# Placing the search batches of a narrow slot ahead of its product with V, in a fused attention and feed-forward kernel

## Chip, cores, metric

One Trainium2 chip, one core. The metric is the device time of one execution in microseconds (us).

## What is computed

x is [4096, 512]. With xn = layernorm(x), the result is x + attention(xn) + ffn(xn).

```python
fused = einsum('btc,fc->btf', xn, W_attn)        # 16 heads, head width 32
# q and k: 24 columns of a standard part and 8 of a low part, scaled per head by w_std, w_rec
scores = einsum('bhqd,bhkd->bhqk', Qf, Kf) / sqrt(32)
probs = softmax(where(causal, scores, -inf))     # T = 4096, causal
out = einsum('bhqk,bhkd->bhqd', probs, V)
attention = einsum('btc,oc->bto', out, W_proj)
# ffn: silu(xn @ fp8(gate_w) * s) * (xn @ fp8(up_w) * s), then @ fp8(down_w) * s
```

## The kernel before

A first phase computes queries, keys, values and the feed-forward part by tiles of 512 tokens and writes q, k and v to scratch in HBM. The second phase does the attention, one head after another, and this is where the change lies.

A head is cut into 72 pairs (`PAIRS`). A pair is two blocks of 128 keys against one tile of 512 queries. Query tile i (0 to 7) has 2i full pairs and then two diagonal pairs: the first 512 + 384 columns wide, the second 256 + 128 = 384 (`width_of`). So the last pair of every query tile, and only this one, is narrower than `QT` = 512. These are the pairs 1, 5, 11, 19, 29, 41, 55 and 71 of a head.

TensorE works in slots, one for each pair. Slot n of head and k = n mod 72 issues, in the order of the program: the first score product of pair n + 1 (`score_step(it, n + 1, 0)`, L1131, two matmuls that write half of the partitions each, and on the diagonal two mask matmuls, L1136), the product of pair n - 3 with V (`product_step`, `PV_LAG` = 3), the second score product of pair n + 1 (`score_step(it, n + 1, 1)`), and in some slots two search batches. ScalarE takes an exponential after each score product (L1375, `exp_step`), and a score product waits (`exp_done`) until the exponential of the score product two before it has left its bank, since there are two banks of scores.

The product with V has two forms. Even pairs use f32 operands (L1160). Odd pairs (`in_halves`) use three 16-bit passes (L1172): the high parts of the probabilities with two parts of V, and their low parts, which GpSimd makes (L1080). All narrow pairs are odd, so a narrow product is three passes over 256 columns in one half of the array and 128 columns in the other.

The search finds, for the next head, each query's largest score, by which the exponentials are shifted. It has 68 batches per head (`BATCHES`): "rows" (two matmuls of 32x128 by 512 columns, L942), "rest" (four of 256 columns, L949) and "diag" (16 small ones, L958 and L963). `batch_slots` puts them two by two into slots whose product is of an odd pair, which are the even slots: slots 68 and 70 of the head before and 0 to 62 of the head itself. In the first head they are packed into slots 4 to 64 with three extra slots (`OPENING_SLOT`). VectorE takes the row maxima of every batch (`dve_search`, L974, L977, L982, L983), in program order with the copies of finished output tiles (L1258) and the shift (L1000).

A batch writes one of two pairs of banks and waits until VectorE has taken the maxima of the batch two before it:

```python
banks = search_ps[:, c % 2 * 2:c % 2 * 2 + 2, :]
...
if c >= 2:
    pe.wait_ge(search_used, base["chunk"] + (c - 1))
```

`search_used` goes up by one for each batch whose maxima are taken. The first batch of a head also waits for its copies of q and k in SBUF (`rep_early`), and batches `LATE_BATCH` and `DIAG_BATCH` for later loads.

Of the kernel before, what the change touches and what calls it, by code (L numbers as in the profile page):

```python
# [24 lines left out]
QT = 512  # L25
# [740 lines left out]
PV_LAG = 3  # L766
# [13 lines left out]
def width_of(n):  # L780
    return sum(st[3] for st in PAIRS[n % NPAIR][1])
# [19 lines left out]
def batches_at(slot, opening=False):  # L801

    return [c for c in range(NBATCH) if (OPENING_SLOT if opening else BATCH_SLOT)[c] == slot]


def searched_in(head, slot):

    return head + (2 if slot >= BEGIN_SLOT else 1)
# [36 lines left out]
def attention_phase(nc, a, keep, scratch, out):  # L845
    with ExitStack() as ctx:  # L846
# [78 lines left out]
        def pe_search(pe, base, c):  # L925
            kind, g, j, y = BATCHES[c]
            b = base["buffer"]
            banks = search_ps[:, c % 2 * 2:c % 2 * 2 + 2, :]
            if c == 0:
                pe.wait_ge(rep_early[b], base["copies"])  # L930
                pe.wait_ge(shift_ready, base["head"])
            if c == LATE_BATCH:
                pe.wait_ge(rep_late[b], base["copies"])
            if c == DIAG_BATCH:
                pe.wait_ge(early_loaded[b], base["loads"])
                pe.wait_ge(late_loaded[b], base["loads"])
            if c >= 2:
                pe.wait_ge(search_used, base["chunk"] + (c - 1))
            if kind == "rows":
                for x in (2 * y, 2 * y + 1):  # L940
                    tile = slice(x * D, (x + 1) * D)
                    mm = nc.tensor.matmul(banks[:, x % 2, :], q_rep[b][tile, g * P:(g + 1) * P],  # L942
                                          k_rep[b][tile, j * QT:(j + 1) * QT], start=True, stop=True)
            elif kind == "rest":
                for a in (0, 1):
                    group = g * HALF_GROUPS + 2 * y + a
                    for x in (2, 3):
                        tile = slice(x * D, (x + 1) * D)
                        mm = nc.tensor.matmul(banks[:, x - 2, a * 2 * P:(a + 1) * 2 * P],  # L949
                                              q_rep[b][tile, group * P:(group + 1) * P],  # L950
                                              k_rep[b][tile, group * QT:group * QT + 2 * P],
                                              start=True, stop=True)
            else:
                for x in range(TB):
                    r, bank, blocks = g * TB + x, x // 2, 1 + x % 2
                    col, width = x % 2 * P, blocks * P
                    for h in HALVES:
                        nc.tensor.matmul(banks[h:h + 2 * D, bank, col:col + width],  # L958
                                         q_sb[b][0:ROWS, r * P + h:r * P + h + 2 * D],
                                         k_sb[b][0:ROWS, (r + 1) * P - width:(r + 1) * P],  # L960
                                         start=True, stop=False)
                    for h in HALVES:
                        mm = nc.tensor.matmul(banks[h:h + 2 * D, bank, col + width - P:col + width],  # L963
                                              keep["ident16"][:, h:h + 2 * D], keep["mask_qk"][:, :],
                                              start=False, stop=True)
            mm.then_inc(search_ready, 1)
# [24 lines left out]
        def pe_turn(pe, base):  # L991
            pe.wait_ge(max_ready, base["head"] + 1)
            nc.tensor.transpose(search[0][0:NB, 0:P], head_max[:, :], keep["ident"][:, :])\
                .then_inc(max_turned, 1)
# [42 lines left out]
        def search_base(it, ahead):  # L1037

            return {"buffer": ahead % 2,
                    "head": it * 2 + ahead,  # L1040
                    "chunk": it * (2 * NBATCH) + (ahead - 1) * NBATCH,

                    "copies": it * COPIES + (ahead + 1) // 2 * COPIES,

                    "loads": it * LOADS + (ahead // 2 + 1) * LOADS,

                    "shifts": it * 16 + ((ahead - 1) // 2 + 1) * 16}
# [66 lines left out]
        def _(pe):  # L1114
# [4 lines left out]
            def score_step(it, n, x):  # L1119

                head, k = divmod(n, NPAIR)
                s, m = head % 2, 2 * n + x
                if k == 0 and x == 0:
                    pe.wait_ge(shift_loaded[s], it * 16 + (head // 2 + 1) * 16)
                if m >= BANKS:
                    pe.wait_ge(exp_done, it * (2 * NIT) + (m + 1 - BANKS))
                i, steps = PAIRS[k]
                j, q0, _, width, diag = steps[x]
                bank = scores[m % BANKS]
                for h in HALVES:  # L1130
                    mm = nc.tensor.matmul(bank[h:h + 2 * D, 0:width],  # L1131
                                          k_sb[s][0:ROWS + 1, j * P + h:j * P + h + 2 * D],
                                          q_sb[s][0:ROWS + 1, i * QT + q0:(i + 1) * QT],
                                          start=True, stop=not diag)
                for h in HALVES if diag else ():
                    mm = nc.tensor.matmul(bank[h:h + 2 * D, 0:P], keep["ident16"][:, h:h + 2 * D],  # L1136
                                          keep["mask_kq"][:, :], start=False, stop=True)
                mm.then_inc(scores_ready, 1)
# [39 lines left out]
            def slot(it, n, last=False, searching=True):  # L1178

                head, k = divmod(n, NPAIR)  # L1180
                ahead = searched_in(head, k)
                base = search_base(it, ahead) if searching and (not last or ahead == 1) else None
                scored = n + 1 < NIT or not last
                if k == LATE_SLOT and head < 2:
                    pe.wait_ge(late_loaded[head], it * LOADS + LOADS)
                if scored:
                    score_step(it, n + 1, 0)
                if n >= PV_LAG:
                    product_step(it, n - PV_LAG)
                if scored:  # L1190
                    score_step(it, n + 1, 1)
                for c in batches_at(k, it == 0 and ahead == 1) if base else ():
                    pe_search(pe, base, c)
                if base and k == END_SLOT + 1:
                    pe_turn(pe, base)
# [14 lines left out]
            for n in range(PV_LAG):  # L1210
                slot(0, n, searching=False)
            pe.wait_ge(filled, 6)
            for it in range(LAST_IT):
                for n in range(PV_LAG, NIT + PV_LAG):
                    slot(it, n)
            for n in range(PV_LAG, NPAIR):
                slot(LAST_IT, n, last=True)
# [396 lines left out]
```

## Time and profile before

| | |
|---|---|
| median of 3 runs | 2712.04 us (2711.25 to 2717.26) |
| profiled execution | 2716.32 us, its span 2714.5 us |
| mean granted TensorE clock | 0.988 |
| TensorE matmul busy | 2553.1 us (94%) |
| VectorE busy | 1787.7 us (66%) |
| ScalarE busy | 1498.7 us (55%) |
| GpSimd busy | 1061.5 us (39%) |
| scores, L1131 | 4608 matmuls, 809.5 us |
| product with V, L1160 and L1172 | 605.5 us, and 351.9 + 230.6 us |
| search rows, L942 | 1680 matmuls, 174.9 us |

Busy times of matmuls overlap, since two or four can run beside each other in parts of the array, and each has a tail: a matmul of 512 columns is shown with 0.38 us, and the next one in the same part starts 0.22 us after it. In the timeline, rows that follow each other without a gap are merged: "0.81 ... x4" is the stretch from the first one's start to the last one's end. PE is TensorE's matmuls, PEld its weight loads, DVE VectorE, ACT ScalarE, POOL GpSimd, SP the queue that issues DMAs.

### The profile page before, as it was taken

How to read it: one execution, taken by the hardware profiler on the slowest of the kernel's cores; microseconds unless marked ns; L12 is line 12 of the kernel's file. 1: busy time of each engine (PE TensorE's matmuls, PEld its weight loads, DVE VectorE, ACT ScalarE, POOL GpSimd, SP SyncE). 2: the span in 40 equal slices, each digit the busy share in tenths (PEclk: the TensorE clock that was granted, in tenths of full speed). 3: DMA queues.
4: the chain of work that ended last, by engine and by line, in shares of the span. 5: the costliest groups of instructions: out<-in, count | busy, mean ns of one | idle time of the engine just before them, and what ended most of it. 6: DMA issues, size and time to landing. Idle time of an engine off the chain costs nothing. (4 is left out here: it accounts for less than half of the span.)

```text
span 2714.5 us, 47802 instructions
## 1 busy us (share of the span) xinstructions
PE 2553.1 (94%) x19401; PEld 1144.9 (42%) x19424; DVE 1787.7 (66%) x2020; ACT 1498.7 (55%) x2705; POOL 1061.5 (39%) x658
## 2 busy tenths in 40 slices
PE   3899999999997899999999999999999999999788
PEld 1344444444443344444444444444444444434233
DVE  6634434444544777878778778778787787785565
ACT  3522222222222567777777777777777777767343
POOL 0000000000003455556556555565565565556453
PEclk9999999999998999999999999999999999999899
DMA  7310110011014221221212212212212112112554
GB/s 273 110 69 20 49 69 31 34 65 47 19 65 83 69 66 49 67 53 53 73 41 59 80 37 61 72 44 67 55 51 72 49 52 81 37 48 88 172 160 149
DMA packets 168581, 192.57 MB, mean 71 GB/s; under 512 B 93580, under 2 KB 112524, under 8 KB 168364
## 3 DMA queue, kind: packets, MB, share of 16 engines
q1 hardware_dynamic: 164016, 177.84, 22.1%
q10 hardware_dynamic: 4348, 11.69, 1.4%
q8 instruction: 153, 2.51, 0.4%
q14 instruction: 64, 0.52, 0.1%
HBM read 113.67 MB, written 75.43 MB: 70 GB/s over the span
## 5 line engine op out<-in xcount | busy, mean ns | idle before, releaser
L1375 ACT ACTIVATE probs<-scores_out 128x512 f32<-128x512 f32 (+3 forms) x2304 | 1229.2, 560 | 544.9 <-PE scores_out L1131 376.6
L1080 POOL TENSOR_TENSOR probs_low<-probs 128x1024 f16<-128x1024 f32 (+1 forms) x576 | 957.5, 1664 | 776.4 <-ACT probs L1375 776.2
L974 DVE TENSOR_REDUCE row_max<-search 128x2 f32<-128x1024 f32 x840 | 988.7, 1220 | 223.3 <-PE search L942 222.9
L1131 PE MATMUL scores_out<-q_sb,k_sb 97*64 97x512 f16 (+3 forms) x4608 | 809.5, 371 | 71.1 <-ACT probs L1375 46.4
L1160 PE MATMUL scores_out<-probs,v_sb 128*64 128x512 f32 (+1 forms) x2304 | 605.5, 584 | 0.0
L1131 PEld LDWEIGHTS scores_out<-q_sb,k_sb 97*64 97x64 f16 x4608 | 272.3, 108 | 659.4 <-ACT probs L1375 488.7
L1172 PE MATMUL scores_out<-probs,v_parts 128*64 128x512 bf16 (+2 forms) x2304 | 351.9, 360 | 0.0
L340 PE MATMUL gate_up_ps<-xt_part,gate_up 128*128 128x512 f16 x1536 | 341.4, 381 | 3.6 <-ACT gate L438 2.2
L1172 PE MATMUL scores_out<-probs_low,v_parts 128*64 128x512 f16 (+2 forms) x1152 | 230.6, 350 | 0.0
L340 PEld LDWEIGHTS gate_up_ps<-xt_part,gate_up 128*128 128x128 bf16 x1536 | 147.7, 98 | 185.1 <-issue 8.5
L606 DVE SCALAR_TENSOR_TENSOR fuse<-gate_up_ps,up_scale,gate 128x512 f32<-128x512 f32 x96 | 72.1, 751 | 190.7 <-PE gate_up_ps L340 182.8
L942 PE MATMUL search<-attn_part,parts 32*128 32x512 f16 x1680 | 174.9, 386 | 16.8 <-DVE row_max L977 7.8
L367 PE MATMUL turn_acc<-down,fuse_part 128*128 128x512 bf16 x745 | 168.0, 379 | 14.8 <-DVE fuse_part L612 14.0
L438 ACT ACTIVATE gate<-gate_up_ps,gu_scale_sb 128x512 f32<-128x512 f32 x96 | 65.8, 687 | 208.2 <-PE gate_up_ps L340 208.2
L1160 PEld LDWEIGHTS scores_out<-probs,v_sb 128*64 128x64 f32 x2304 | 156.6, 138 | 55.0 <-issue 10.1
L321 PE MATMUL turn_acc<-xt_part,w_qk_sb 128*128 128x512 f16 x768 | 169.8, 382 | 7.7 <-DVE qk_part L553 6.2
L1172 PEld LDWEIGHTS scores_out<-probs,v_parts 128*64 128x64 f16 x2304 | 139.2, 110 | 80.4 <-issue 2.3
L264 POOL PARTITION_ALL_REDUCE w_peak<-w_peak x1 | 0.4, 368 | 383.2 <-DVE w_peak L569 383.2
L422 ACT ACTIVATE qk_part<-turn_acc,feat 128x512 f16<-128x512 f32 x64 | 44.0, 687 | 154.6 <-PE turn_acc L321 140.0
L553 DVE SCALAR_TENSOR_TENSOR qk_part<-turn_acc,feat,qk_part 128x512 f16<-128x512 f32 x64 | 48.1, 751 | 113.9 <-ACT qk_part L422 113.9
L321 PEld LDWEIGHTS turn_acc<-xt_part,w_qk_sb 128*128 128x128 f16 x768 | 74.9, 98 | 101.3 <-DVE qk_part L553 9.5
L367 PEld LDWEIGHTS turn_acc<-down,fuse_part 128*128 128x128 f16 x768 | 74.6, 98 | 100.0 <-issue 16.0
(147 smaller groups left out, 1941.5 us busy)
## 6 DMA issues: line engine op xcount, KB each, us to landing
out_scratch<-out_sb SPq DMA_DIRECT2D x120, 256.0 KB
qk_scratch<-qk_part SPq DMA_DIRECT2D x128, 128.0 KB, 2.1
v_scratch<-v_rows SPq DMA_DIRECT2D x32, 512.0 KB, 2.6
v_sb<-v_scratch SPq DMA_DIRECT2D x16, 1024.0 KB, 11.1
attn_part<-qk_scratch SPq DMA_DIRECT2D x30, 512.0 KB
k_sb<-qk_scratch SPq DMA_DIRECT2D x96, 128.0 KB, 2.6
q_sb<-qk_scratch SPq DMA_DIRECT2D x48, 224.0 KB, 3.8
x_sb<-in_x SPq DMA_DIRECT2D x8, 1024.0 KB, 14.7
```

The source lines that it names most:

```text
L321: mm = nc.tensor.matmul(acc[n % 2][:, :], w_qk[:, n // CC, wp, c, f * P:(f + 1) * P], xt_part[:, xp, c, :], **edge)
L340: mm = nc.tensor.matmul(gu[k][i % 2][:, :], gate_up[:, k, c, i * P:(i + 1) * P], xt_part[:, part, c, :], start=(c == 0 and part == 0), sto ...
L367: mm = nc.tensor.matmul(acc[n % 2][:, :], fuse_part[:, part, i, b * P:(b + 1) * P], down[:, i, :], start=(i == 0 and part == 0), stop=(i = ...
L438: nc.scalar.activation(gate[:, i % 2, :], gu[0][i % 2][:, :], ACT.Silu, scale=gu_scale[:, 0, i:i + 1]).then_inc(silu_ready, 1)
L606: nc.vector.scalar_tensor_tensor(out=fuse[:, i % 2, :], in0=gu[1][i % 2][:, :], scalar=up_scale[:, i:i + 1], in1=gate[:, i % 2, :], op0=AL ...
L942: mm = nc.tensor.matmul(banks[:, x % 2, :], q_rep[b][tile, g * P:(g + 1) * P], k_rep[b][tile, j * QT:(j + 1) * QT], start=True, stop=True)
L974: ins = nc.vector.reduce_max(row_max[:, lo:lo + 2, j], banks, AX.X)
L1080: nc.gpsimd.tensor_tensor(probs_low[:, buf, 0:width], probs[:, n % NP_BUF, 0:width], probs_high[:, n % NP_BUF, 0:width, 1], ALU.subtract)\
L1131: mm = nc.tensor.matmul(bank[h:h + 2 * D, 0:width], k_sb[s][0:ROWS + 1, j * P + h:j * P + h + 2 * D], q_sb[s][0:ROWS + 1, i * QT + q0:(i + ...
L1160: mm = nc.tensor.matmul(bank[HALVES[x]:HALVES[x] + 2 * D, q0:QT], v_sb[s][:, j, :], probs[:, n % NP_BUF, col:col + width], start=first_pai ...
L1172: mm = nc.tensor.matmul(bank[HALVES[x]:HALVES[x] + 2 * D, q0:QT], v_parts[s][:, j, at:at + 2 * D], rhs, start=first_pair and part == 0 and ...
L1375: nc.scalar.activation(probs[:, n % NP_BUF, col:col + width], scores[m % BANKS][:, 0:width], ACT.Exp, scale=EXP_SCALE).then_inc(exp_done, 1)
```

## The change

In a slot whose product is narrow, the search batches are issued after the slot's first score product and ahead of its product with V. In all other slots they stay behind the second score product. Slots that have search batches and a narrow product are 2, 4, 8, 14, 22, 32, 44 and 58 of a head (in the opening head the same without 2).

```diff
@@ -1183,13 +1183,17 @@
                 scored = n + 1 < NIT or not last
                 if k == LATE_SLOT and head < 2:
                     pe.wait_ge(late_loaded[head], it * LOADS + LOADS)
+                batches = batches_at(k, it == 0 and ahead == 1) if base else ()
+                narrow = width_of(n - PV_LAG) < QT
                 if scored:
                     score_step(it, n + 1, 0)
+                for c in batches if narrow else ():
+                    pe_search(pe, base, c)
                 if n >= PV_LAG:
                     product_step(it, n - PV_LAG)
                 if scored:
                     score_step(it, n + 1, 1)
-                for c in batches_at(k, it == 0 and ahead == 1) if base else ():
+                for c in () if narrow else batches:
                     pe_search(pe, base, c)
                 if base and k == END_SLOT + 1:
                     pe_turn(pe, base)
```

VectorE's, ScalarE's, GpSimd's and the DMA queues' programs are unchanged, and so is the order of the batches.

## Rows read from the trace of the kernel before

**Rows 1.** Busy time by stretch: us, PE, PEld, DVE, ACT, POOL, clock, DMA share, GB/s.
```profile
857.00:988.00 131.00, 112.66 (x963) 48.41 (x965) 85.03 (x88) 79.00 (x146) 66.70 (x42) 0.92 0.35 81
988.00:1628.00 640.00, 628.03 (x5848) 286.21 (x5846) 503.38 (x518) 467.10 (x873) 370.51 (x223) 1.00 0.21 58
```

**Rows 2.** Line L1000 from 980 to 2370 us: durations, first and last start.
```profile
L1000 DVE TENSOR_SCALAR shift<-search x14: 277/278/280, 982.1 to 2364.7; 32x128 f16<-32x128 f32 x14
```

**Rows 3.** Who waited for whom: us in total, times, longest.
```profile
PEld search L942 <- DVE row_max L974: 76.2, 290, 2.4
```

**Rows 4.** Timeline of slot 14, all engines: start, us, instruction [idle before, releaser].
```profile
1539.99 2.36 DVE L974 TENSOR_REDUCE row_max<-search 128x2 f32<-128x1024 f32 x2 [0.49 <-PE search L942]
...
1540.78 0.81 PE L1131 MATMUL scores_out<-q_sb,k_sb 97*64 97x512 f16 x4
...
1541.22 0.28 PE L1172 MATMUL scores_out<-probs,v_parts 128*64 128x128 bf16 x2
...
1541.42 0.39 PE L1172 MATMUL scores_out<-probs,v_parts 128*64 128x256 bf16 x2
...
1541.65 0.27 PE L1172 MATMUL scores_out<-probs_low,v_parts 128*64 128x256 f16 x1
...
1542.06 0.41 PE L1131 MATMUL scores_out<-q_sb,k_sb 97*64 97x512 f16 x2
1542.39 0.10 PEld L942 LDWEIGHTS search<-attn_part,parts 32*128 32x128 f16 x4 [0.23 <-DVE row_max L974]
1542.40 0.40 PE L942 MATMUL search<-attn_part,parts 32*128 32x512 f16 x4
...
1542.72 0.41 PE L1131 MATMUL scores_out<-q_sb,k_sb 97*64 97x512 f16 x2
...
1543.83 0.60 PE L1131 MATMUL scores_out<-q_sb,k_sb 97*64 97x512 f16 x4
```

**Rows 5.** Timeline of ScalarE in slot 14, in two short windows.
```profile
1541.41 1.08 ACT L1375 ACTIVATE probs<-scores_out 128x512 f32<-128x512 f32 x2 [0.48 <-PE scores_out L1131]
...
1542.51 0.60 ACT L1375 ACTIVATE probs<-scores_out 128x512 f32<-128x512 f32 x1
```

**Rows 6.** Timeline of VectorE: maxima of slots 6, 20 and 56.
```profile
1531.35 2.35 DVE L974 TENSOR_REDUCE row_max<-search 128x2 f32<-128x1024 f32 x2
...
1551.37 2.36 DVE L974 TENSOR_REDUCE row_max<-search 128x2 f32<-128x1024 f32 x2 [0.58 <-PE search L942]
...
1604.99 0.68 DVE L983 TENSOR_REDUCE row_max<-search 128x2 f32<-128x512 f32 x1
```

**Rows 7.** Timeline of TensorE: scores in and after slots 4, 8, 22, 58.
```profile
1527.07 0.27 PE L1131 MATMUL scores_out<-q_sb,k_sb 97*64 97x256 f16 x1
...
1528.37 0.41 PE L1131 MATMUL scores_out<-q_sb,k_sb 97*64 97x512 f16 x2
...
1534.27 0.41 PE L1131 MATMUL scores_out<-q_sb,k_sb 97*64 97x512 f16 x2
...
1554.87 0.41 PE L1131 MATMUL scores_out<-q_sb,k_sb 97*64 97x512 f16 x2
...
1606.24 0.41 PE L1131 MATMUL scores_out<-q_sb,k_sb 97*64 97x512 f16 x2
...
1607.63 0.38 PE L1131 MATMUL scores_out<-q_sb,k_sb 97*64 97x512 f16 x2
```

**Rows 8.** Timeline of TensorE in the opening head: slots 18 and 21.
```profile
900.37 0.61 PE L942 MATMUL search<-attn_part,parts 32*128 32x512 f16 x2 [7.38 <-DVE row_max L977]
...
908.43 0.39 PE L942 MATMUL search<-attn_part,parts 32*128 32x512 f16 x2
909.54 0.39 PE L942 MATMUL search<-attn_part,parts 32*128 32x512 f16 x2 [0.72 <-DVE row_max L974]
909.86 0.41 PE L1131 MATMUL scores_out<-q_sb,k_sb 97*64 97x512 f16 x2
```

**Rows 9.** Timeline of VectorE in the opening head, slot 15.
```profile
898.40 0.69 DVE L1258 COPY out_sb<-scores_out 128x512 f32<-128x512 f32 x1 [8.51 <-DMA out_scratch<-out_sb]
```

## The prediction

> **What bounds the kernel now.** I read the table by stage first. More than half of the time is one repeating stage, the attention over heads 1 to 14, and there TensorE is busy 628 of 640 us at full clock [rows 1]. The shift of each head's maximum comes once per head: 14 of them from 982.1 to 2364.7, so a head takes 1382.6 / 13 = 106.35 us [rows 2]. (Head 14 shares VectorE with the start of the projection and is longer; I count it like the others.) In the list of waits one entry is to be remembered: weight loads of the search wait for the row maxima, 76.2 us in 290 waits [rows 3]. In TensorE's own order the last thing that a search batch waits for is already VectorE.
>
> The timeline of one narrow slot shows how close both are. Take slot 14 of the head that runs from 1521 to 1627 us; names: S0 and S1 are a slot's two score products, D is the end of the row maximum of the previous pair's second batch. Now [rows 4]: four score matmuls from 1540.78 (S1 of slot 13, S0 of slot 14; their last starts at 1540.78 + 0.81 - 0.38 = 1541.21), the narrow product from 1541.22 (its last low pass starts at 1541.65 and streams 256 columns, 0.11, so 1541.76), S1 at 1542.06, search at 1542.40, the next S0 at 1542.72. TensorE stands still 0.30 us between 1541.76 and 1542.06, because S1 needs the exponential that ends at 1541.41 + 0.60 = 1542.01 [rows 5]. All slots whose product is narrow have this hole, 8 per head; wide slots have none, since a wide product streams three passes of 512 columns, 3 x 0.22 us, where the narrow one streams three of 256, 0.34.
>
> **The change, part by part.** No instruction is added or removed; the two batches of 8 slots per head (2, 4, 8, 14, 22, 32, 44, 58) move ahead of the product. The batches issue no DMA, but two waits move with them, and product and S1 are now queued behind these.
>
> *What the hole could give.* If nothing held the batches: search from 1541.21 + 0.32 = 1541.53, product 0.32 later (1541.85), S1 at + 0.34 = 1542.19, next S0 not before its own exponential (the second of two that end at 1541.41 + 1.08 = 1542.49 [rows 5]) + 0.05 = 1542.54 instead of 1542.72: 0.18 gained in that slot. Not the full 0.30, since ScalarE is next in line.
>
> *What holds them.* Batch c waits until the maxima of batch c-2 are done, for they use the same two banks. VectorE needs 2.36 us for a pair, works on the pair of slot 12 from 1539.99, and so D = 1542.35 [rows 4]. The first batch of slot 14 is free (its banks were done halfway, at about 1541.2), the second isn't: today the search's weight loads start at 1542.39, released by VectorE [rows 4]. In its new place the second batch would be ready at about 1541.6 and is held 0.8 us, and now with the product and S1 behind it.
>
> *The sum for slot 14.* Second batch at D + 0.06 = 1542.41. Product at + 0.32 = 1542.73 (the distance from search to the next matmul now, 1542.40 to 1542.72). Narrow product 0.34: three passes of 256 columns, 0.23 for two by 1541.42 to 1541.65 and 0.11 for the third; the 128-column passes go beside them in the other half of the array. S1 at 1543.07. Next S0 at + 0.22 = 1543.29 (two steps back to back differ by 0.60 - 0.38), against 1542.72: 0.57 lost. Then ScalarE: S1's exponential ends 1.05 after S1 (1542.06 to 1542.51 + 0.60), 1544.12; the one behind it 0.48 later, 1544.60; the S0 of slot 16 needs it + 0.05 = 1544.65, and would otherwise stand at 1543.83 + 0.22 + 0.57 = 1544.62. Another 0.03, so **0.60 us lost**. Slots 2, 32 and 44 repeat these rows with the same distances; 32 and 44 lose 0.60 each, slot 2 only 0.57, since its successor is a diagonal slot in which that exponential isn't late.
>
> *The slots that differ* [rows 6, 7]. Slot 4: slot 2 has pushed TensorE back 0.57 and not VectorE, which goes on without a pause after slot 2's D (0.38 ahead of its next S0 as in slot 14, 1524.66) and is done with the next pair at + 2.36, 1527.0; S0 at 1527.07 + 0.57 = 1527.64, search behind its 384 columns (0.16) and the break (0.10) at 1527.90, free. Product at + 0.32 = 1528.22, S1 at 1528.58 (passes of 256, 0.36 here), 0.13 for its 128 columns, next S0 1528.71 against 1528.37 + 0.57: 0.23 gained. Slot 8: D = 1533.70, 0.34 later from the slots ahead and 0.03 earlier since slot 6's maxima no longer start behind a copy: 1534.01; + 0.06 + 0.32 + 0.34 + 0.22 = 1534.95 against 1534.27 + 0.34: 0.34 lost. Slot 22: the conversion of V on ScalarE has delayed TensorE in slot 20, so D = 1551.37 + 2.36 = 1553.73 is early; the chain gives 1554.67 against 1554.87: 0.20 gained, and some 0.04 given back to exponentials, as it comes within 0.02 of them. Slot 58: diagonal batches, whose maxima are short; D = 1604.99 + 0.68 = 1605.67 falls before the second batch's turn. S1 now at 1606.24, S0's last matmul 0.85 before it, search from 1605.61 for 1607.63 - 1606.24 - 0.22 = 1.17, product 0.34, S1, 0.22: 1607.34 against 1607.63, 0.29 gained and by the same count of exponentials 0.06 given back: 0.23.
>
> *Per head:* 0.57 - 0.23 + 0.34 + 3 x 0.60 - 0.16 - 0.23 = **2.09 us lost**, 29.3 us over heads 1 to 14. Head 15 has no search. In the opening head (head 0) seven slots are narrow; what 4, 8 and 14 lose is swallowed by TensorE's wait of 7.38 us in slot 18 [rows 8]. It goes by the clock on the wall: VectorE stands there in front of a copy that waits for a store [rows 9], and the store is queued on SP behind loads that wait for nothing on TensorE. Slots 22, 32, 44 lose 0.60 each and 58 gains about 0.1: 1.7 us. How a held second batch looks stands there already: 908.43, then 909.54 with 0.72 idle for VectorE, then the next score at 909.86, again 0.32 on [rows 8]. Sum: **31.0 us**. The profiled execution has 2716.3 us (span 2714.5 and 1.8 around it) and would have 2747.3; it stood 4.3 above the median, so I forecast 2712.0 + 31.0 = **2743 us**.
>
> *What the trace of before doesn't show:* a product straight after a search. Nearest rows: search to score 0.32 [rows 4], score to score 0.22 without the 0.10 break. I take 0.32, as product and score both use half of the array's columns; 0.22 would take 0.10 x 8 x 14 = 11 us off (2732). Above: 0.43, if one weight load of 0.11 more lies bare, adds 12 us (2755). The narrow product: 0.34 by its columns, at most 0.54 by its whole stretch now (1541.22 to 1541.76), part of which is S0 still running in one half.
>
> The Trainium skill (TensorEngine Tiling (Array Packing), Key Properties) says that a change of tiling mode drains TensorE. The break of 0.10 at either end of a search [rows 4] agrees with it; by that rule the product pays it too, and with no drain the sum would be the 2732.
>
> **Rivals.** (1) *Faster: the second batch isn't held.* Speaks for it: slots 4, 22 and 58, where VectorE is ahead. Against: D of the other slots. Decides from D = 1541.78 on in slot 14, that is 0.57 us earlier than now; below that the slot gains up to 0.18. All eight free: 5 x 0.18 and the three others as above, 1.5 per head, some 23 us: 2689. (2) *No change: the loss is given back* by slack behind it, as the DMA wait does in the opening head. Against: in the steady heads wide slots follow each other without a hole, and nothing there ends at a fixed time. 2712 to 2717. (3) *The narrow product takes its whole 0.54* after a search: 0.20 x 8 x 14 = 22 us more, 2765. (4) *The clock falls.* Eight holes of 0.3 become five of about 0.9 us per head. Speaks for it: the opening stretch, with holes of several us, had a granted clock of 0.92; against: the stretch with 8 holes in each head had 1.00 [rows 1]. At 0.92 each of 14 heads would take 0.08 x 106.35 = 8.5 us more on top, 119 us: 2862. The Trainium skill (TensorE: Matmul & The Clock Gate, A second HAM failure mode: psum-queue depth-cycling) tells of such frequent short idling that toggles the clock; by it this fourth case is the one, and the trace so far doesn't bear it out.
>
> **Numbers.** Chances: forecast 0.85, rival 1 0.03, rival 2 0.03, rival 3 0.07, rival 4 0.02. A measurement of this kernel can tell about 0.2%, 5.4 us, from no change. Range 2732 to 2755: the bounds of the search-to-product step; rivals 3 and 4 and the tails of the forecast lie outside it. Slower 0.94, same 0.03, faster 0.03.
>
> **What would show it.** Right: the head at 108.4 us; in slots 2, 8, 14, 32, 44 a gap of about 0.8 us between the first and the second batch's matmuls, released by VectorE; waits of the search for the maxima up from 76 us by 5 x 14 x 0.8 = some 55; the wait of S1 for ScalarE gone in narrow slots; the product 0.32 after the last search matmul; DVE's pair in the slot after a held one with more idle time ahead. Wrong: both batches of slot 14 together ahead of the product (rival 1), a head still at 106.3 (rival 2), over 0.5 us from the narrow product's first matmul to S1 (rival 3), a granted clock under 0.98 in heads 1 to 13 (rival 4).

## The result, and the profile after

The changed kernel takes 2744.4 us in the median (2741.3 to 2746.4), the kernel before 2714.7 us in the runs beside it: a ratio of 1.0109, with a 95% interval of 1.0096 to 1.0122. It is 29.7 us slower; 31.0 were forecast. Its profiled execution has a span of 2739.5 us, 25.0 above the one of before. The 4.7 between these two differences is the scatter of single executions (those of before lie between 2711.3 and 2717.3 us), so that the medians come within 1.3 us of the forecast is in part luck; the time per head is the sharper measure.

The shift of the maximum comes once per head, so its rows give the time per head, as [rows 2] did. Of the kernel after, first the shifts of heads 1 to 14, then all 16:

```profile
L1000 DVE TENSOR_SCALAR shift<-search x14: 278/279/280, 984.6 to 2392.8; 32x128 f16<-32x128 f32 x14
```
```profile
L1000 DVE TENSOR_SCALAR shift<-search x16: 278/279/280, 851.9 to 2508.2; 32x128 f16<-32x128 f32 x16
```

A steady head takes 1408.2 / 13 = 108.32 us instead of 106.35, 1.97 more. Thirteen of them make 25.6 us, as much as the whole difference of 25.0: the stage that was expected to pay has paid all of it. The rest cancels: the first phase 1.3 us later, the opening head 132.7 us instead of 131.5, head 14 115.4 instead of 115.6, and what comes after the last shift 231.3 instead of 234.2.

Slot 14 in the timeline after, in the same head as in [rows 4] (first start us, then duration; the stretch is 12.86 us later than before), first VectorE's maxima, then TensorE:

```profile
1552.86 4.62 DVE L974 TENSOR_REDUCE row_max<-search 128x2 f32<-128x1024 f32 x4 [0.49 <-PE search L942]
```
```profile
1553.64 0.81 PE L1131 MATMUL scores_out<-q_sb,k_sb 97*64 97x512 f16 x4
...
1554.38 0.39 PE L942 MATMUL search<-attn_part,parts 32*128 32x512 f16 x2
...
1555.27 0.10 PEld L942 LDWEIGHTS search<-attn_part,parts 32*128 32x128 f16 x2 [0.80 <-DVE row_max L974]
1555.27 0.39 PE L942 MATMUL search<-attn_part,parts 32*128 32x512 f16 x2 [0.50 <-DVE row_max L974]
...
1555.59 0.30 PE L1172 MATMUL scores_out<-probs,v_parts 128*64 128x128 bf16 x3
...
1555.79 0.38 PE L1131 MATMUL scores_out<-q_sb,k_sb 97*64 97x512 f16 x1
...
1555.85 0.27 PE L1172 MATMUL scores_out<-probs_low,v_parts 128*64 128x256 f16 x1
1555.96 0.59 PE L1131 MATMUL scores_out<-q_sb,k_sb 97*64 97x512 f16 x3
```

The first batch starts at 1554.38 and the second at 1555.27, 0.89 us later, with 0.80 us idle of the weight loads and 0.50 us idle of the matmuls put down to VectorE's maxima. The first two maxima of the row of four are those of slot 12, and end at 1552.86 + 2.36 = 1555.22, 0.05 ahead of the second batch. The product follows 0.32 us after the second batch, the second score product at 1555.79 in one half of the array and 1555.96 in the other. The list of waits (us in total, times, longest) answers to [rows 3]; first a second row of before, for the rest batches, then the two of after:

```profile
PEld search L949 <- DVE row_max L974: 3.4, 15, 0.2
```
```profile
PEld search L942 <- DVE row_max L974: 117.7, 278, 3.4
...
PEld search L949 <- DVE row_max L974: 16.7, 28, 0.8
```

76.2 + 3.4 = 79.6 us have become 134.4, 54.8 more, where some 55 were forecast. The granted clock stays where it was in [rows 1]:

```profile
988.00:1638.00 650.00, 630.32 (x5828) 289.16 (x5826) 501.23 (x517) 460.86 (x871) 369.65 (x223) 1.00 0.21 57
```

Slot by slot, from the starts of the score products in the two traces of that head, how much later (+) or earlier (-) the kernel after leaves a slot and its successors:

| slots | forecast us | measured us |
|---|---|---|
| 2 | +0.57 | +0.39 |
| 4 | -0.23 | -0.28 |
| 6 | 0 | +0.03 |
| 8 | +0.34 | +0.35 |
| 14, 32, 44, each | +0.60 | +0.64, +0.64, +0.63 |
| 22 | -0.16 | -0.13 |
| 58 | -0.23 | -0.25 |
| 18 and all others | 0 | -0.04 |
| head | +2.09 | +1.97 |

### The profile page after: what moved, and what is told of

It is laid out like the page before. It is cut to its first block and busy times, and to the rows that moved or that the text cites. A ratio compares the mean times of both kernels' runs of the same rounds, so it can differ in the third digit from the quotient of the medians.

```text
span 2739.5 us, 47802 instructions
## 1 busy us (share of the span) xinstructions
PE 2563.7 (94%) x19401; PEld 1156.9 (42%) x19424; DVE 1786.6 (65%) x2020; ACT 1485.4 (54%) x2705; POOL 1059.5 (39%) x658
## 5 line engine op out<-in xcount | busy, mean ns | idle before, releaser
L1379 ACT ACTIVATE probs<-scores_out 128x512 f32<-128x512 f32 (+3 forms) x2304 | 1216.4, 560 | 583.1 <-PE scores_out L1131 427.6
L1131 PE MATMUL scores_out<-q_sb,k_sb 97*64 97x512 f16 (+3 forms) x4608 | 826.6, 370 | 51.2 <-ACT probs L1379 41.9
L1160 PE MATMUL scores_out<-probs,v_sb 128*64 128x512 f32 (+1 forms) x2304 | 619.1, 584 | 0.0
L1131 PEld LDWEIGHTS scores_out<-q_sb,k_sb 97*64 97x64 f16 x4608 | 287.1, 108 | 607.5 <-ACT probs L1379 441.0
L1172 PE MATMUL scores_out<-probs,v_parts 128*64 128x512 bf16 (+2 forms) x2304 | 335.3, 361 | 0.0
L942 PE MATMUL search<-attn_part,parts 32*128 32x512 f16 x1680 | 198.5, 385 | 44.9 <-DVE row_max L974 37.5
L1160 PEld LDWEIGHTS scores_out<-probs,v_sb 128*64 128x64 f32 x2304 | 172.2, 138 | 46.0 <-issue 2.7
L1172 PEld LDWEIGHTS scores_out<-probs,v_parts 128*64 128x64 f16 x2304 | 118.1, 110 | 83.5 <-ACT probs L1379 16.3
L1136 PE MATMUL scores_out<-mask_kq,ident 128*64 128x128 bf16 x1024 | 125.6, 222 | 0.0
L942 PEld LDWEIGHTS search<-attn_part,parts 32*128 32x128 f16 x1680 | 53.9, 91 | 168.5 <-DVE row_max L974 117.7
```

The costliest lines, as they stand in the source:

```text
L1131: mm = nc.tensor.matmul(bank[h:h + 2 * D, 0:width], k_sb[s][0:ROWS + 1, j * P + h:j * P + h + 2 * D], q_sb[s][0:ROWS + 1, i * QT + q0:(i + ...
L1160: mm = nc.tensor.matmul(bank[HALVES[x]:HALVES[x] + 2 * D, q0:QT], v_sb[s][:, j, :], probs[:, n % NP_BUF, col:col + width], start=first_pai ...
L1172: mm = nc.tensor.matmul(bank[HALVES[x]:HALVES[x] + 2 * D, q0:QT], v_parts[s][:, j, at:at + 2 * D], rhs, start=first_pair and part == 0 and ...
L1379: nc.scalar.activation(probs[:, n % NP_BUF, col:col + width], scores[m % BANKS][:, 0:width], ACT.Exp, scale=EXP_SCALE).then_inc(exp_done, 1)
```

## The experiments

All ratios are against the kernel before, run on the same chip. The loops below are those of TensorE's `slot`.

**Only the first batch ahead.** In narrow slots one batch goes ahead of the product, the other stays behind the second score product.

```diff
-                for c in batches if narrow else ():
+                for c in batches[:1] if narrow else ():
                     pe_search(pe, base, c)
...
-                for c in () if narrow else batches:
+                for c in batches[1:] if narrow else batches:
```

> In narrow slots only the first batch of the pair goes ahead of the product; the second stays behind the second score product. Theory (the second batch is held by VectorE's maxima, with product and scores behind it): the first batch's banks are free, so nothing is held. Slot 14: product at 1541.85, second score product 1542.19, second batch 1542.51, next score 1542.83 against 1542.72, 0.11 lost, since two separate batches pay two breaks; slots 2, 4, 8, 22, 32, 44 much the same, slot 58 gains about 0.2. Some 0.6 us per head, +5 to +12 us, about 2723. Rival A (a search between a score product and a product with V costs its 0.6 us by itself, by breaks and weight loads): as slow as the changed kernel, +30 us or more. Rival B (the late second score product and its exponential cost it): between, as that product is late by 0.13 us only: about +5.

Measured: 2718.0 us, ratio 1.0010 (1.0001 to 1.0020), +3 us, a little under the expected +5 to +12. Slot 14 in TensorE's timeline:

```profile
1542.10 0.39 PE L942 MATMUL search<-attn_part,parts 32*128 32x512 f16 x2
1542.42 0.30 PE L1172 MATMUL scores_out<-probs,v_parts 128*64 128x128 bf16 x3
...
1542.67 0.27 PE L1172 MATMUL scores_out<-probs_low,v_parts 128*64 128x256 f16 x1
1542.78 0.38 PE L1131 MATMUL scores_out<-q_sb,k_sb 97*64 97x512 f16 x1
1543.09 0.39 PE L942 MATMUL search<-attn_part,parts 32*128 32x512 f16 x2
```

No idle time stands in these rows; the slot loses 0.10 us (0.11 forecast) to the two breaks more. A search ahead of the product costs little if it needn't wait, so rival A is out. Rival B (+5) is as near to the total as the theory is, and is left to the next run. A head loses 0.22 us instead of 0.6, since slot 58 gained 0.33 instead of 0.2 and slot 8 gained 0.11 where it was to lose as much.

**Both batches behind the product, ahead of the second score product.**

```diff
                 if scored:
                     score_step(it, n + 1, 0)
-                for c in batches if narrow else ():
-                    pe_search(pe, base, c)
                 if n >= PV_LAG:
                     product_step(it, n - PV_LAG)
+                for c in batches if narrow else ():
+                    pe_search(pe, base, c)
                 if scored:
                     score_step(it, n + 1, 1)
```

> In narrow slots both batches stand between the product with V and the second score product. Theory: the hold on VectorE stays (the second batch of slot 14 starts at 1542.41 as in the changed kernel), but the product isn't behind it: second score product 1542.73, next score 1542.95, 0.23 lost and 0.03 more by exponentials; slots 2, 32, 44 the same; slot 8 about 0; slots 4, 22, 58 gain 0.28, 0.16, 0.23. Sum 0.35 us per head, +5 us, 2719. Rival (position ahead of the second score product is what costs, through its exponential, which is late by 0.67 us instead of 1.0): two thirds of the loss, +20 us.

Measured: 2720.6 us, ratio 1.0020 (1.0010 to 1.0029), +5.4 us. Slot 14:

```profile
1546.86 0.27 PE L1172 MATMUL scores_out<-probs_low,v_parts 128*64 128x256 f16 x1
1547.06 0.39 PE L942 MATMUL search<-attn_part,parts 32*128 32x512 f16 x2
1547.62 0.39 PE L942 MATMUL search<-attn_part,parts 32*128 32x512 f16 x2 [0.17 <-DVE row_max L974]
1547.93 0.62 PE L1131 MATMUL scores_out<-q_sb,k_sb 97*64 97x512 f16 x4
```

The two batches are now 0.56 us apart instead of 0.89, as the first one starts later and VectorE finishes when it did. The slot loses 0.24 us and 0.05 behind it (0.23 and 0.03 forecast). The late second score product isn't the main cost: here it is 0.66 us late, against 1.03 in the kernel after, and the slot loses 0.29 us instead of 0.64; over the kernel +5.4 us instead of the rival's +20.

**The change in slots 14, 32 and 44 alone.**

```diff
-                narrow = width_of(n - PV_LAG) < QT
+                narrow = k in (14, 32, 44)
```

> The change in slots 14, 32 and 44 alone. Theory: each loses 0.6 us (0.64 by the trace of after), 1.9 per head, 14 heads and two slots of the opening head: +28 us, as much as the whole change. Rival (the loss lies in all eight slots alike): 3/8 of it, +11 us.

Measured: 2740.4 us, ratio 1.0097 (1.0082 to 1.0113), +25.4 us. Three of eight slots carry nearly the whole loss; the others cancel.

**The change in slots 22 and 58 alone.**

```diff
-                narrow = width_of(n - PV_LAG) < QT
+                narrow = k in (22, 58) and not (it == 0 and ahead == 1)
```

> The change in slots 22 and 58 alone, outside the opening head. Theory: VectorE is ahead there, nothing is held, and the hole of 0.3 us is filled: 0.13 and 0.25 us gained per head, -5 us (0.2%), 2709. Rival (breaks): 2/8 of the loss, +7 us.

Measured: 2707.6 us, ratio 0.9972 (0.9962 to 0.9983), -7 us (-5 expected; 0.38 us per steady head): the same edit makes the kernel faster where VectorE is done in time, or nearly so. Slot 22 (before: [rows 7], 1554.87):

```profile
1550.88 0.52 PE L942 MATMUL search<-attn_part,parts 32*128 32x512 f16 x4
1551.33 0.31 PE L1172 MATMUL scores_out<-probs,v_parts 128*64 128x128 bf16 x3
```

Both batches go out within one row of 0.52 us; a pair without any hold has 0.39 or 0.40, so slot 22 is still held by 0.12 us, and gains all the same.

**Half maxima, order of after.** The direct test of the cause: nothing is changed on TensorE, only how long VectorE takes.

```diff
-LIFT = 18 * math.log(2.0) * math.sqrt(D)
+LIFT = 2 * math.log(2.0) * math.sqrt(D)
...
-                ins = nc.vector.reduce_max(row_max[:, lo:lo + 2, j], banks, AX.X)
+                ins = nc.vector.reduce_max(row_max[:, lo:lo + 2, j], banks[:, :, 0:QT // 2], AX.X)
```

> The changed order, with VectorE's maxima of the rows batches taken over 256 of the 512 columns, and a smaller lift of the exponentials so that they stay finite; the output isn't the reference's. TensorE's program is that of the changed kernel. Theory: the maxima of a batch take 0.7 instead of 1.2 us, so D comes 1.1 us earlier, the second batch is free in every narrow slot, and the hole is filled: 0.18 us gained in slots 2, 14, 32, 44 and up to 0.4 in 8, 1.5 to 1.8 us per head, -23 to -27 us, about 2690. Rival A (order, breaks or exponentials cost it, not the hold): still +30 us, 2744.

Measured: 2678.7 us, ratio 0.9861 (0.9846 to 0.9876), -38 us, 11 more than the expectation's -27. The timelines of VectorE and of TensorE around slot 14:

```profile
1524.86 1.29 DVE L974 TENSOR_REDUCE row_max<-search 128x2 f32<-128x512 f32 x2 [1.55 <-PE search L942]
```
```profile
1526.38 0.40 PE L942 MATMUL search<-attn_part,parts 32*128 32x512 f16 x4
1526.71 0.30 PE L1172 MATMUL scores_out<-probs,v_parts 128*64 128x128 bf16 x3
...
1526.93 0.40 PE L1131 MATMUL scores_out<-q_sb,k_sb 97*64 97x512 f16 x1
```

VectorE is done at 1526.15, before the search starts at 1526.38, and all four matmuls go out in one row. The same program on TensorE that lost 0.64 us in this slot now gains 0.18. Of 38 us, however, not all are this; that is what the control below is for. The shifts of heads 2 to 14:

```profile
L1000 DVE TENSOR_SCALAR shift<-search x13: 278/279/280, 1082.3 to 2334.0; 32x128 f16<-32x128 f32 x13
```

That is 1251.7 / 12 = 104.31 us per steady head.

**Half maxima, order of before** (the same two lines, and `narrow = False`).

> Control: the order of before with the same halved maxima. Theory: TensorE never waits long for VectorE in the order of before, so all that can be gained are the small waits of slots 18, 28 and 40, 0.07 each: -3 us, same as before. Rival (VectorE's work bounds the kernel in the order of before too): -20 us or more.

Measured: 2701.3 us, ratio 0.9946 (0.9931 to 0.9962), -15.6 us. The expectation (-3) was missed by 12.6 us, most of the way to its rival's -20. Against this control the order of after gains 38.2 - 15.6 = 22.6 us (23 by rival 1 of the prediction), and per head 104.31 against 106.00 us in the two traces. Where the control's own gain is, its shifts show: the first two, those of heads 2 to 14, and all; then the first two of before:

```profile
L1000 DVE TENSOR_SCALAR shift<-search x2: 279/279/279, 852.2 to 977.9; 32x128 f16<-32x128 f32 x2
...
L1000 DVE TENSOR_SCALAR shift<-search x13: 278/279/280, 1083.9 to 2355.9; 32x128 f16<-32x128 f32 x13
...
L1000 DVE TENSOR_SCALAR shift<-search x16: 278/279/280, 852.2 to 2464.8; 32x128 f16<-32x128 f32 x16
```
```profile
L1000 DVE TENSOR_SCALAR shift<-search x2: 278/278/279, 850.6 to 982.1; 32x128 f16<-32x128 f32 x2
```

The opening head takes 125.7 us instead of 131.5, a steady head 1272.0 / 12 = 106.00 instead of 106.35 (slots 18, 28, 40 and 70, 0.07 to 0.09 each), and head 14 108.9 instead of 115.6: VectorE does hold up the opening head, with its packed batches, and head 14, in which it also splits the projection's weights. Of head 14's 6.7 us a part is the clock: granted were 1.00 of it in this run and 0.97 in the one of before. In the steady heads VectorE costs little in the order of before: 0.35 us per head, where 0.21 was forecast with slot 70 left out.

**Both batches behind the product in slots 4, 22 and 58 alone.** The edit of the second experiment with `narrow = k in (4, 22, 58) and not (it == 0 and ahead == 1)`.

> Both batches between product and second score product in slots 4, 22 and 58 alone, outside the opening head; all others as before. Theory: these are the slots in which VectorE is done in time for this place: 0.28 + 0.16 + 0.23 us gained per head, 14 heads: -9 us (0.35%), 2705. Rival (the place costs exponentials as much as it fills): 0 to +5 us.

Measured: 2705.9 us, ratio 0.9960 (0.9946 to 0.9974). A second time, on another chip:

> The kernel with slots 4, 22 and 58 alone again, on the same chip as the one before: 0.67 us per head, -9 us, ratio 0.996 to 0.997.

Measured: 2704.0 us, ratio 0.9964 (0.9951 to 0.9978). So -11 us both times (-9 forecast); a head takes 105.65 us, 0.70 less, which is 9.1 us over 13 heads. This beats both kernels.

**That, and the first batch ahead in slot 8.**

```diff
+                one = batches[:1] if k == 8 and not (it == 0 and ahead == 1) else ()
                 if scored:
                     score_step(it, n + 1, 0)
+                for c in one:
+                    pe_search(pe, base, c)
...
-                for c in () if narrow else batches:
+                for c in () if narrow else batches[len(one):]:
```

> Each narrow slot as its own D allows: both batches between product and second score product in slots 4, 22 and 58, in slot 8 the first batch alone ahead of the product, slots 2, 14, 32 and 44 as before, the opening head as before. Theory: 0.67 us per head as in the run of slots 4, 22 and 58, and 0.1 from slot 8 (measured in the run with only first batches ahead): 0.77 x 14 = 11 us, 2705. Rival (slot 8's gain was only the delay that slots 2 and 4 had given TensorE there): no better than slots 4, 22 and 58 alone.

Measured: 2704.1 us, ratio 0.9960 (0.9946 to 0.9973), not to be told from the 2704.0 of the kernel without it. Slot 8 gains its 0.11 us, but slot 12 is held for 0.2 us, where it lost 0.06 to 0.08 without it:

```profile
1529.77 0.39 PE L949 MATMUL search<-attn_part,parts 32*128 32x256 f16 x4
...
1535.38 0.59 PE L942 MATMUL search<-attn_part,parts 32*128 32x512 f16 x4
```

The pair of slot 12 takes 0.59 us instead of 0.39. VectorE isn't later by this edit: its maxima of slot 8 end 0.6 us earlier than without it. Ahead of the next pair of maxima, however, stands the copy of a finished output tile:

```profile
1532.57 0.69 DVE L1265 COPY out_sb<-scores_out 128x512 f32<-128x512 f32 x1 [0.70 <-PE scores_out L1172]
```

The copy waits also for the store of an earlier tile (`out_saved`), which lands 16.83 us behind the head's first score product with the edit and 16.79 without; its own product (slot 8) had ended 2.9 us before, so the row's releaser isn't what it waited for. So the copy starts when it did (16.92 and 16.88), the maxima behind it end when they did, and TensorE, 0.11 us earlier, waits for them in slot 12.

**All search slots, wide ones too.** `narrow = n >= PV_LAG`.

> The batches ahead of the product in every slot that has them, wide ones too. Theory: VectorE's pair then starts 0.9 us earlier everywhere, so the pairs are again 2.84 us apart and wide slots aren't held; each pays about 0.04 us to ScalarE's chain of exponentials; after a narrow slot the copy and the shorter distance hold the next pair by about 0.3 us, which takes back what the hole gave. Some 1 to 2 us per head, +15 to +28 us, about 2735. Rival (every search ahead of a product costs 0.6 us): 34 x 0.6 = 20 us per head, +280 us.

Measured: 2725.9 us, ratio 1.0033 (1.0022 to 1.0044), +9 us: slower, but by less than the +15 to +28 expected. A head takes 106.84 us, 0.49 more and not 1 to 2. Slot 14, and then slot 16:

```profile
1545.12 0.39 PE L942 MATMUL search<-attn_part,parts 32*128 32x512 f16 x4
1545.44 0.30 PE L1172 MATMUL scores_out<-probs,v_parts 128*64 128x128 bf16 x3
...
1547.71 0.64 PE L942 MATMUL search<-attn_part,parts 32*128 32x512 f16 x4
```

With the pair of slot 12 earlier too, slot 14 isn't held and gains 0.23; slot 16 behind it is held (0.64 us for four matmuls) and gives 0.27 back, as do slots 34 and 46, and slots 12 and 13 lost 0.14 and 0.03. Of the other wide slots, slot 6 lost 0.45, and 0, 10, 24, 30 and 42 lost 0.10 to 0.19; the rest stayed within 0.05 either way, where 0.04 was expected of each.

## Why the prediction was right, and where it was off

*What bounds.* Right: the loss is in the steady heads, 25.6 us where the whole execution lost 25.0, at full granted clock.

*The hold.* Right, and shown rather than argued: with VectorE's maxima halved and TensorE's program untouched, the loss turns into the gain that rival 1 had priced (1.69 us per head against the control, 1.5 forecast); with the first batch alone ahead there is nothing to be held and +3 us remain; with the product in front of the hold slot 14 loses 0.24 and 0.05 behind it instead of 0.64. The held slots 14, 32 and 44 alone give +25 us, the free slots 22 and 58 alone -7 us.

*The unknown step,* from a search to a product with V: taken as 0.32, measured 1555.59 - 1555.27 = 0.32. The Trainium skill's rule that a change of tiling mode drains TensorE (TensorEngine Tiling (Array Packing), Key Properties) agrees with that 0.10 above the 0.22 of two products in a row; what happens in the array at that moment no run here shows.

*The narrow product.* 0.34 was taken; its last low pass ends at 1555.85 + 0.11, 0.37 after the product's start. Rival 3 is out. What the prediction didn't have: the half of the array with the passes of 128 columns is through early and begins the next score product 0.17 us ahead of the other half. The later half keeps the forecast's times: in it the next slot's first score product is 0.58 us late (0.57 forecast), slot 15 adds 0.03 (0.03), and slot 16 adds another 0.03 that wasn't forecast. The earlier half is only 0.41 late there, and 0.20 more behind it; the two meet again in slot 16.

*Slot 2* is the term that was mis-sized in the steady head: 0.57 forecast, 0.39 measured. Its successor, slot 3, is the one slot of a head that begins an output tile with a zero product (L1154), in the half that is ahead behind slot 2. The second score product of slot 3, in each half, before and then after:

```profile
1526.26 0.33 PE L1131 MATMUL scores_out<-q_sb,k_sb 97*64 97x384 f16 x1
...
1526.84 0.33 PE L1131 MATMUL scores_out<-q_sb,k_sb 97*64 97x384 f16 x1
```
```profile
1539.14 0.33 PE L1131 MATMUL scores_out<-q_sb,k_sb 97*64 97x384 f16 x1
...
1539.61 0.33 PE L1131 MATMUL scores_out<-q_sb,k_sb 97*64 97x384 f16 x1
```

In slot 3 this half is the later one, by 0.58 us before and 0.47 after. It is the one that was only 0.41 us late, so the slot gives 0.20 us back.

*The heads at the edge.* The opening head was put at +1.7 us and took 1.2 more. The difference can't be told from scatter: in four runs whose order in the opening head is that of before, it took 129.7, 131.4, 131.4 and 130.9 us, against 131.5. Head 14 was counted like the others, +2.09, and took 115.4 instead of 115.6 us. The first score product behind slots 2, 14 and 44 is 0.58 us late in this head too. In slot 16, where TensorE waits for VectorE in both kernels (1.23 us before, 0.66 after), 0.61 us is swallowed. I had noted that this head was longer because of VectorE, and should have drawn that conclusion. The larger part is the clock. In both executions TensorE waits long for VectorE in slot 32, and the granted clock falls behind this wait, but for a shorter time in the one of after. The two stretches, before and then after (us, PE, PEld, DVE, ACT, POOL, clock, DMA share, GB/s):

```profile
2425.00:2432.00 7.00, 6.26 (x28) 1.97 (x28) 3.78 (x5) 2.28 (x4) 0.24 (x2) 0.53 0.18 35
```
```profile
2454.00:2458.00 4.00, 3.73 (x20) 2.23 (x22) 3.07 (x4) 1.08 (x2) 1.20 (x1) 0.57 0.00 0
```

Slot 32 takes 1.06 us more after, and slots 33 to 35, which run in these stretches, 2.0 us less. Two runs of one kernel (slots 4, 22 and 58) differ as much: head 14 took 114.4 us with a granted clock of 0.97 and 111.9 with 1.00. So the cancellation in head 14 is mostly luck of one execution.

The profiled execution is 6.0 us below the forecast of 31.0: 0.5 and 2.3 by these two, 13 x 0.12 = 1.6 in the steady heads, and 2.9 that the stretch after the last shift was shorter, less 1.3 that the first phase was longer. That stretch was between 230 and 234 us in the kernels tried, with no order that goes with the change; why, stays open.

*The rivals.* Rival 2 (given back) holds for the 0.61 us of slot 16 in head 14 alone; rival 4 (the clock) is out, 1.00 in the steady heads. The Trainium skill's account of short idling that toggles the clock (TensorE: Matmul & The Clock Gate, A second HAM failure mode: psum-queue depth-cycling) is not borne out in these heads: 0.50 us of idle matmuls in five slots of each head left the granted clock at 1.00.

## What to carry to other kernels

A hole on the bounding engine can be filled only by work that is ready at that moment. Before work is moved ahead, look at what released it last where it stands now: the search's weight loads started 0.04 us after VectorE was done [rows 4], so in a slot like 14 every step forward was a wait, and in an in-order queue all that stands behind it waits too. Decide it place by place: the same edit cost 0.64 us in one slot and gained 0.25 in another, and the version that moves it only where the other engine is ahead was faster than both.

## What the runs showed of the hardware that was not expected

The two halves of the array can run apart: after three passes of 128 columns in one half and three of 256 in the other, score matmuls started at 1555.79 and 1555.96, 0.17 us apart. The prediction treated the halves as one, yet they run apart in the kernel before too. Its four score matmuls of slots 13 and 14 take 0.81 us in [rows 4], where four that keep together take 0.60, and in slot 3 the halves are 0.58 us apart. So a delay has to be counted in the half that is later, and which half that is can change from one slot to the next.
